# First two batches of a down projection by eight plain products, and weight-block sums formed by GpSimd in the up stage

## The edit

In the down stage the pair of batches 0 and 1 is no longer computed by the seven products but by eight: both batches by 2 x 2 weight blocks, with `o` split plainly (f16 of the integer, and the rest) by VectorE alone; its results go from PSUM straight onto the residual tile. Pairs 1 to 7 keep the seven products; the second pair begins with product 7 in place of product 1. In the gate stage the down weights are only quantised, in eight halves of 768 columns in place of twelve units of 512, and spilled as f32. In the up stage the queue reads a unit of them back every third chunk, and GpSimd forms the four sums, the f16 upper part and the lower part of all eight matrices in place. Some semaphore counts move by one pair (not shown).

```diff
# queue of SyncE, gate stage: load and spill
-            def load_item(t):
-                if t >= 2:
-                    sp.wait_ge(prep_lo, NG + t - 1)
-                if t >= NUH + 2:
-                    spill_unit(t - 2 - NUH)
-                    sp.wait_ge(wdn_out, 32 * (t - 1 - NUH))
...
+            def load_half(h):
+                s, cs, p = h // 2, slice(h % 2 * HS, (h % 2 + 1) * HS), h % 2
+                if h >= 2 and h < NUH + 2:
+                    sp.wait_ge(prep_lo, NG + h - 1)
+                if h >= NUH + 2:
+                    spill_half(h - 2)
+                    sp.wait_ge(wdn_out, 16 * (h - 1 - NUH))
+                sp.dma_start(prep[p][0], wtr[s][:, cs]).then_inc(prep_in[p], 16)
+                for dst, rows in ((prep[p][1], r_rows), (prep[p][2], s_rows)):
...
-            def spill_unit(d):
-                for n, src in enumerate((unit_hi[d % 2], unit_lo[d % 2])):
-                    sp.dma_start(wdn_scr[d][:, n * MC:(n + 1) * MC], src).then_inc(wdn_out, 16)
+            def spill_half(h):
+                sp.wait_ge(prep_w, NG + h + 1)
+                at = (h - NUH) * HS
+                sp.dma_start(wdn_scr[:, at:at + HS], prep[h % 2][0]).then_inc(wdn_out, 16)
+            def load_unit(d):
+                if d >= NU // 2:
+                    sp.wait_ge(split2_ok, 6)
+                wait(sp, unit_ok, d)
+                sp.dma_start(blocks_of(mats)[:, 0:7:2, :], blocks_of(wdn_scr[:, d * UC:(d + 1) * UC])).then_inc(wdn_in, 16)
# up stage, queue of SyncE
+            for n in range(NCH - 1):
+                up_chunk(n, n % 2, n // 2, n == NCH - 2)
+                if n % 3 == 0 and n // 3 < NU:
+                    load_unit(n // 3)
# GpSimd, up stage
+            def unit_sums(d):
+                hi, lo = [wd_unit[d][:, n * MC:(n + 1) * MC] for n in range(2)]
+                pool.wait_ge(wdn_in, 16 * d + 16)
+                nc.gpsimd.tensor_tensor(mat(1), mat(6), mat(0), ALU.add).then_inc(unit_s, 1)
+                nc.gpsimd.tensor_tensor(mat(5), mat(4), mat(6), ALU.subtract).then_inc(unit_s, 1)
+                pool.wait_ge(unit_s, 5 * d + 1)
+                nc.gpsimd.tensor_tensor(mat(3), mat(1), mat(4), ALU.subtract).then_inc(unit_s, 1)
+                pool.wait_ge(unit_s, 5 * d + 3)
+                nc.gpsimd.tensor_tensor(mat(7), mat(2), mat(3), ALU.subtract).then_inc(unit_s, 1)
+                pool.wait_ge(unit_s, 5 * d + 4)
+                nc.gpsimd.tensor_copy(hi, mats).then_inc(unit_s, 1)
+                pool.wait_ge(unit_s, 5 * d + 5)
+                nc.gpsimd.tensor_tensor(lo, mats, hi, ALU.subtract).then_inc(unit_ok, 1)
# VectorE, down stage
-            def whole_o(n, parts):
+            def plain_o(n, parts):
...
-                    link(V.tensor_scalar(hi, q, 1.0 / 64.0, 1536.0, ALU.mult, ALU.add))
-                    upper = V.tensor_scalar(hi, hi, 16.0, -24576.0, ALU.mult, ALU.add)
+                    upper = V.tensor_copy(hi, q)
...
-                    V.scalar_tensor_tensor(lo, q, 0.25, hi, ALU.mult, ALU.subtract).then_inc(e_split if at_end else e_first, 1)
+                    V.tensor_tensor(lo, q, hi, ALU.subtract).then_inc(e_split if at_end else e_first, 1)
...
+            def plain_result(kind):
+                bank = {"c11": z_bank, "c21": y_bank, "c12": w_bank, "c22": x_bank}[kind]
+                q = kinds.index(kind)
+                dve.wait_ge(x_moved[q], 16)
+                dve.wait_ge(e_mm, CPB if kind[2] == "1" else 2 * CPB)
+                V.scalar_tensor_tensor(xr[q], bank, k("cE"), xr[q], ALU.mult, ALU.add).then_inc(d_out, 1)
-            whole_o(0, halves)
-            whole_o(1, halves)
-            whole_o(2, [slice(0, CH)])
...
+            plain_o(0, halves)
+            for n in range(1, 6):
+                plain_o(n, [slice(0, CH)])
             quant_o(6)
...
# TensorE, down stage
+            def plain_chunk(u, c):
+                n, parts = 3 * u + c, halves if u == 0 and c == 0 else [slice(0, CH)]
+                banks = ((z_bank, "A11", "A12"), (y_bank, "A21", "A22")) if u == 0 else ((x_bank, "A21", "A22"), (w_bank, "A11", "A12"))
+                for kh in R2:
+                    if n == 0 and kh == 0:
+                        pe.wait_ge(e_first, 1)
+                    else:
+                        pe.wait_ge(e_split, n + 1)
+                    for bank, *left in banks:
+                        for g in R2:
+                            for j in R2:
+                                hi, lo = [wd(2 * c + j, g, left[kh], part) for part in R2]
+                                at = kh * CH // 2 + j * S
+                                mh, ml = [o_both(n)[:, part, at:at + S] for part in R2]
+                                first, end = c == 0 and kh == 0 and j == 0, c == CPB - 1 and kh == 1 and j == 1
+                                T.matmul(bank[:, g, :], hi, mh, start=first, stop=False)
+                                T.matmul(bank[:, g, :], hi, ml, start=False, stop=False)
+                                last = T.matmul(bank[:, g, :], lo, mh, start=False, stop=end)
+                last.then_inc(e_mm, 1)
...
-            for c in range(CPB):
-                down_step(0, 1, c)
-                down_step(0, 2, c)
-            whole_product(0, 7)
-            whole_product(0, 6)
-            whole_product(0, 5)
-            whole_product(0, 3)
+            for u in R2:
+                for c in range(CPB):
+                    plain_chunk(u, c)
             for i in range(1, B // 2):
-                whole_product(i - 1, 4)
-                whole_product(i, 1)
-                whole_product(i, 7)
+                if i > 1:
+                    whole_product(i - 1, 4)
+                    whole_product(i, 1)
+                    whole_product(i, 7)
+                else:
+                    whole_product(i, 7)
+                    whole_product(i, 1)
```

More of the change, by code:

```diff
@@ L40 @@
 UC = 4 * P
-MC = 7 * P
+MC = 8 * P
 NQ = 2 * B
@@ L117, in adaln_ffn, with mat @@
                 for p in R2]
[L118 to L121, removed]
+        mats = carve(hmem, 128000, MC, F32)
         def blocks_of(v):
             return v.rearrange("p (a c) -> p a c", c=P)
-        def mat(p, n):
-            return mats[p][:, n * P:(n + 1) * P]
+        def mat(n):
+            return mats[:, n * P:(n + 1) * P]
         nat = [[carve(hmem, at + p * 8192, 2048, F32) for p in R3] for at in (slot(11), 65536)]
@@ L209, in adaln_ffn @@
         carry = [mem3(wgf, 16384, 2, S), mem3(hmem, 114688, 2, S)]
-        wd_at = [77824 + 3584 * n for n in range(3)] + [102400 + 3584 * n for n in range(3)] + [3584 * n for n in range(6)]
-        wd_third = [carve(hmem, wd_at[n], m * 2 * MC, F16).rearrange("p (u c) -> p u c", u=m) for n, m in ((0, 3), (3, 3), (6, 6))]
-        wd_mat = {1: 4, 2: 2, 3: 6, 4: 0, 5: 1, 6: 3, 7: 5}
+        wd_at = [77824 + 4096 * n for n in range(3)] + [102400 + 4096 * n for n in range(3)] + [4096 * n for n in range(6)]
+        wd_unit = [carve(hmem, at, 2 * MC, F16) for at in wd_at]
+        wd_mat = {"A11": 4, "A12": 2, "A21": 6, "A22": 0, 1: 4, 2: 2, 3: 7, 4: 0, 5: 1, 6: 3, 7: 5}
         def wd(e, g, k_, part):
-            return carve(hmem, wd_at[2 * e + g] + part * 2 * MC + wd_mat[k_] * 2 * P, P, F16)
+            at = part * MC + wd_mat[k_] * P
+            return wd_unit[2 * e + g][:, at:at + P]
         psum = ctx.enter_context(nc.psum_tensor("psum", [P, 8, 512], F32))
@@ L228, in adaln_ffn @@
                  "gm gp gma gpa shg sg rg cq qf fsig fu fpos fm fma fsel sf rf cG sgn um uma shu su ru cu "
-                 "om oma sfu so ro cO cD gap nb near mg mh").split()
+                 "om oma sfu so ro cO cD cE gap nb near mg mh").split()
         def k(n, w=1):
@@ L282, in adaln_ffn @@
         quant_dve, quant_act = (0, 2, 6, 14), (1, 3, 7, 15, 13, 5, 12, 4, 8, 9, 10, 11)
[L283 to L292, removed]
+        halves_at = {12 + 3 * n + c: h for n in range(4) for c, h in enumerate(((4 * n,), (4 * n + 1, 4 * n + 2), (4 * n + 3,)))}
         def half_slice(w, h):
@@ L483, in _ @@
                     spill_scales()
[L484 to L487, removed]
+                    load_half(0)
+                    load_half(1)
+                for h in halves_at.get(n - 1, ()):
+                    load_half(h + 2)
                 if n > 0:
                     store_gate(n - 1, 0)
-                for t in late_items(n - 1):
-                    load_item(t + 2)
             store_gate(NSG - 2, 1)
-            for t in early_items(NSG - 2):
-                load_item(t + 2)
+            load_half(2 * NUH - 1)
             store_gate(NSG - 2, 0)
@@ L509, in _ @@
             sp.wait_ge(g_stored[1], 16 * NCH // 2)
-            for d in (NU - 2, NU - 1):
-                sp.wait_ge(prep_lo, NG + NUH + d + 1)
-                spill_unit(d)
+            for h in (2 * NUH - 2, 2 * NUH - 1):
+                spill_half(h)
             sp.wait_ge(flag_ok, 1)
@@ L533, in up_chunk @@
```

(154 more changed lines are left out.)

83 lines of the change are left out of this document (20 added, 63 removed).

## What the kernel has to compute

```python
def _L0_ffn_ref(x, w_gate, w_up, w_down):
    def act_qdq(x):                      # 16 bits, one scale for the whole tensor
        scale = jnp.maximum(jnp.max(jnp.abs(x)) / 32767.0, 1e-12)
        return jnp.clip(jnp.round(x / scale), -32768.0, 32767.0) * scale
    def lpbq_dequant(w):                 # 4 bits, one scale for 32 inputs
        wb = w.reshape(O, I // 32, 32)
        s = jnp.maximum(jnp.max(jnp.abs(wb), axis=-1, keepdims=True) / 7.0, 1e-12)
        return (jnp.clip(jnp.round(wb / s), -8.0, 7.0) * s).reshape(O, I)
    x = act_qdq(x)
    up = act_qdq(x @ lpbq_dequant(w_up).T)
    gate = act_qdq(x @ lpbq_dequant(w_gate).T)
    sig = fixed_qdq_u16(jax.nn.sigmoid(gate))
    gate = act_qdq(gate * sig)
    o = act_qdq(gate * up)
    return o @ lpbq_dequant(w_down).T

x = x + _L0_ffn_ref(_L0_cond_ref(x, itok_B_0_6, ...), w_gate, w_up, w_down)
```

## Baseline

| | before |
|---|---|
| time, median of 3 (lowest to highest) | 1715.59 us (1715.44 to 1718.83) |
| the profiled execution: its time, its span | 1715.87 us, 1714.1 us |
| PE busy, share of the span | 1625.3 us, 95% |
| DVE busy | 1383.1 us, 81% |
| ACT busy | 1002.0 us, 58% |
| POOL busy | 211.6 us, 12% |
| first and last start of a down matmul (L1838) | 1228.1 and 1709.9 us |

### One profiled run, no edit

One profiled execution on the slowest core, in us unless ns is written; L12 is line 12 of the kernel. 1 busy time (PEld: TensorE's weight loads), 2 busy tenths in 40 slices (PEclk: granted clock), 3 DMA queues, 4 the chain that ended last, 5 costly groups with the idle time before them and its releaser, 6 DMA issues.

```text
span 1714.1 us, 19940 instructions
## 1 busy us (share of the span) xinstructions
PE 1625.3 (95%) x7212; PEld 733.1 (43%) x7212; DVE 1383.1 (81%) x1510; ACT 1002.0 (58%) x794; POOL 211.6 (12%) x145
## 2 busy tenths in 40 slices
PE   8998989999999877999999999999876999999999
PEld 3444544444444333444444444444332444444444
DVE  4986788898889755698888888788788999989972
ACT  2565566323333232488778787787466866677640
POOL 1043000000011332100000000000011212121221
PEclk9999999999999998999999999999988999999999
DMA  9663403452567545787777777788864676557621
GB/s 361 210 230 108 151 6 143 172 204 116 168 210 213 166 155 202 253 322 254 256 252 256 253 258 245 250 279 301 314 231 182 247 271 268 222 210 305 258 74 49
DMA packets 111853, 369.62 MB, mean 216 GB/s; under 512 B 12642, under 2 KB 22418, under 8 KB 92322
## 3 DMA queue, kind: packets, MB, share of 16 engines
q1 hardware_dynamic: 103058, 351.87, 58.1%
q10 hardware_dynamic: 8720, 16.78, 2.6%
HBM read 220.08 MB, written 148.53 MB: 215 GB/s over the span
## 4 chain that ended last, share of the span: by engine, by line
PE 71%; DVE 12%; ACT 4%; issue 4%; DMA 4%; SPq 3%; POOL 1%; DVEq 0%; ACTq 0%; POOLq 0%
PE psum L1742 9%; PE psum L1743 9%; PE psum L1744 9%; PE psum L1838 6%; PE psum L1786 6%; PE psum L1787 6%; PE psum L1788 6%; PE psum L1839 6%; PE psum L1840 6%; PE psum L1663 3%; SPq L412 2%; PE psum L1650 2%; DVE wgs L1508 2%; DMA wdn_scr<-hmem 2%; POOL hmem L694 1%
## 5 line engine op out<-in xcount | busy, mean ns | idle before, releaser
L1742 PE MATMUL psum<-hmem 128*128 128x512 f16 x768 | 291.1, 379 | 0.0
L1744 PE MATMUL psum<-hmem 128*128 128x512 f16 x768 | 291.1, 379 | 0.0
L1743 PE MATMUL psum<-hmem 128*128 128x512 f16 x768 | 291.1, 379 | 0.0
L1786 PE MATMUL psum<-hmem,wgs 128*128 128x512 f16 x672 | 258.0, 384 | 29.3 <-DVE hmem L1285 14.9
L1838 PE MATMUL psum<-hmem 128*128 128x512 f16 x612 | 236.9, 387 | 36.0 <-DVE hmem L1566 19.2
L1787 PE MATMUL psum<-hmem,wgs 128*128 128x512 f16 x672 | 257.7, 383 | 0.0
L1788 PE MATMUL psum<-hmem,wgs 128*128 128x512 f16 x672 | 257.5, 383 | 0.0
L1839 PE MATMUL psum<-hmem 128*128 128x512 f16 x612 | 236.8, 387 | 0.0
L1840 PE MATMUL psum<-hmem 128*128 128x512 f16 x612 | 236.1, 386 | 0.0
L1415 DVE TENSOR_REDUCE umax<-hmem 128x2048 f32 (+1 forms) x47 | 107.4, 2286 | 60.2 <-ACT wgs L904 56.3
L1224 DVE CUSTOM_DVE_ANT_0 hmem<-psum,hmem 128x512 f32<-128x512 f32 x192 | 126.6, 685 | 30.3 <-PE psum L1788 28.9
(11 more groups left out here) (186 smaller groups left out, 2610.5 us busy)
## 6 DMA issues: line engine op xcount, KB each, us to landing
gate_scr<-hmem SPq DMA_DIRECT2D x48, 1024.0 KB, 4.8
hmem<-gate_scr SPq DMA_DIRECT2D x48, 1024.0 KB, 7.7
hmem<-up_scr SPq DMA_DIRECT2D x48, 1024.0 KB, 6.6
up_scr<-hmem SPq DMA_DIRECT2D x47, 1024.0 KB, 4.8
hmem<-xT_in SPq DMA_DIRECT2D x16, 1024.0 KB, 5.4
hmem<-x_in SPq DMA_DIRECT2D x16, 1024.0 KB, 6.4
wgs<-g_scr SPq DMA_DIRECT2D x32, 512.0 KB, 6.6
hmem<-xT_in SPq DMA_DIRECT2D x32, 512.0 KB, 4.2
```

Source lines behind the costliest of these rows:

```text
L1742: T.matmul(half[m % 2][:, o, :], hi, ah, start=(kt == 0), stop=False)
L1743: T.matmul(half[m % 2][:, o, :], hi, al, start=False, stop=False)
L1744: last = T.matmul(half[m % 2][:, o, :], lo, ah, start=False, stop=(kt == HK - 1))
L1786: T.matmul(bank[:, g, :], hi, mh, start=first, stop=False, skip_group_check=chained)
```

## Timing with the edit

Change in run time: -3.6%.

The changed kernel takes 1655.32 us (median of 4, 1654.52 to 1657.71) against 1716.68 us for the kernel before, measured beside it: ratio 0.9644, 95% interval 0.9627 to 0.966. The profiled execution has a span of 1652.7 us, TensorE 98% busy, against 1714.1 us and 95%.

The account below looks back on a forecast made before the run. TensorE was taken to bound the up stage and steady down stage, but not the head of the down stage or the end of the gate stage. 1715.6 - 28 - 18 + 2 = 1672 us, range 1652 to 1697.

Parts of the forecast that it names:

- Gate stage, forecast -18 us: End of gate stage: eight rounds of load, quantise and spill replace twelve, saving 18 us.
- the guess that half of the 36 us lost would return: End of gate stage, 560 to 700 us: half of TensorE's 36 us loss expected back, -18 us.
- GpSimd's and ScalarE's steps, which the forecast named beside the count: Gate stage: rounds go without these engines' steps, named with eight rounds for twelve in the joint -18 us.
- Down stage, forecast -28 us: Head of down stage: 7.8 us of extra matmuls, most of a 42 us loss vanishes, 6 left; net -28 us.
- 6 us for the slow start: Head of down stage: 6 of the 42 us loss left for the slow start and the step into the second pair.
- The reason as I gave it: Head of down stage: each split chunk feeds 48 matmuls (10.4 us) at once, without combinations or GpSimd's padding between.
- Up stage, forecast +2 us: Up stage: VectorE, 83% busy under a full TensorE, shares with GpSimd's added work; charged only +2 us.
- my estimate was 80: Up stage: GpSimd's four sums, copy and subtraction for each of twelve units, estimated at some 80 us in all.
- The way to slower that I named: VectorE stays the down head's limit (+8 us), spills still gate loads, sharing costs 6 us: 1730 us; chance of slower 0.04.

Follow-up runs that it names:

- the best order tried: Changed kernel with twelve rounds of 512 columns in place of eight of 768, both rounds of a step ahead of the store of gate results: 1671.67 us.
- the old split alone: Changed kernel, eight products kept, first pair's six chunks split by quantising, two scalings for the upper part and a fused multiply and subtract: 1660.3 us.

## Review

### Why the prediction was right, and which term was too small

The forecast was 1672 us, 1652 to 1697; the kernel takes 1655.3 us. Direction, places and mechanisms held; the saving, 44 us, was forecast too small by 17 us, and nearly all of that is one term.

The main cause of the 61 us is two stalls of TensorE that the change removes: 36 us at the end of the gate stage (27 idle, some 9 through a lower granted clock, 0.94 in the mean against 1.00), where VectorE waited 45.1 us for scale rows behind a queue that spilled and reloaded weight units and now waits 3.9 us, and 25 us at the head of the down stage, where TensorE waited for VectorE's sums and results. With only the weights path changed the kernel took 1680 us, 37 less than before; the eight products give the other 25.

**Gate stage, forecast -18 us, measured -36 us.** The step that failed is the guess that half of the 36 us lost would return; all of it did. I counted rounds (one round spills a finished weight unit and loads the next) and did not ask what a step, 84 matmuls, can hold. The queue does one thing after the other: a round is 4.7 us until the spill has landed and 4.1 us of issues, and in a step the queue also stands until VectorE has used what was loaded. With twelve rounds, two a step, a step took 22.7 us in the best order tried and 25.9 us in the kernel before (means of four), above the 18.2 us of matmuls, so every step lost the difference. With eight rounds most steps have one, the loop fits under the matmuls (18.1 us a step), and the loss does not halve but ends. Runs: twelve rounds in place of eight cost 16.4 us; twelve with the old order, the second quantisation behind the last quadrant and its reload behind the store, cost 27 us. The remaining 8 us of the gate stage (473.0 before, 464.8 with twelve rounds in the old order) lie with what a round held: sums, upper and lower part, and two f16 spills of 448 KB together in place of one of 256 KB. These were not separated; GpSimd's and ScalarE's steps, which the forecast named beside the count, stand in these 8 us and not in the other 28, so they were the smaller part. A chain of 6.0 us on GpSimd put into each of the eight rounds cost 5.8 us; ScalarE's step was not tried by itself.

**Down stage, forecast -28 us, measured -25.3 us.** The sum was right: 36 more matmuls (7.8 us) against a loss that fell from 42 to 10 us in the first 115 us, where the forecast had left 6 us for the slow start. What carries it is when VectorE comes to the second pair's first sum of activations. Before, that was 95.4 us after the first down matmul, and behind the sum stood the result, still in PSUM, for which TensorE waited longest, 15.5 us. After, it is 59.5 us after the first down matmul, and the sum is ready 1.4 us before TensorE needs it, since the 288 matmuls of the first pair last 62.4 us. In the timelines, before (L1557 sums and L1566 results on VectorE, then TensorE):

```profile
1322.27 1.28 DVE L1566 SCALAR_TENSOR_TENSOR hmem<-psum,K,hmem 128x1024 f32<-128x1024 f32 x1
1323.47 3.48 DVE L1557 TENSOR_TENSOR hmem<-hmem 128x2048 f16<-128x2048 f16 x3
...
1329.14 1.27 DVE L1566 SCALAR_TENSOR_TENSOR hmem<-psum,K,hmem 128x1024 f32<-128x1024 f32 x1
...
1330.56 0.59 PE L1838 MATMUL psum<-hmem 128*128 128x512 f16 x1 [15.55 <-DVE hmem L1566]
```

and after, the first sum of the second pair (L1537) and the first matmul that needs a later one:

```profile
1251.51 1.22 DVE L1537 TENSOR_TENSOR hmem<-hmem 128x2048 f16<-128x2048 f16 x1
...
1258.52 0.39 PE L1836 MATMUL psum<-hmem 128*128 128x512 f16 x1 [1.63 <-DVE hmem L1537]
```

The reason as I gave it, that 48 matmuls on each chunk cover VectorE, is half of it. With the old split alone, some 11 us more of VectorE, the down stage took 3.5 us more. The margin is thin: with the old split and the twelve sums put back as work that nobody reads, TensorE's matmuls unchanged, the kernel took 1673.7 us, and 17.5 us of the down stage's 25.3 came back. So most of the gain is VectorE's 25 us of work that the eight products do not need. The other 8 us were not separated: in that run the first pair's matmuls still never wait for a sum, and ScalarE and GpSimd still have none of their steps for the first pair's split and results.

**Up stage, forecast +2 us, measured -0.4 us.** GpSimd worked 72.3 us there (my estimate was 80), and VectorE's busy time grew by 10.2 us, from 413.1 to 423.3 us. TensorE stayed busy for all of 497 us, so the 17% of the stage in which VectorE had been idle took it up.

**The way to slower that I named** read VectorE's 97.8 busy us in the first 115 us as a limit that would stay. VectorE is as busy now, 97.7 us, but in the same time it prepares work for 482 matmuls instead of 338. A busy share says that an engine works, not how much of the next engine's work it releases.

### What to carry to other kernels

Where a serial queue and an in-order engine feed each other once a step, add up what the loop holds (landing of the spill, issues, the engine's part) and compare it with the step of the engine that bounds: here a loop that fell below it gave back the whole loss, and a forecast by a share of the loss came out at half. At the head of a stage more work on the bounding engine can be the cheaper choice (7.8 us of matmuls for 33 us of stalls here), if it needs fewer operands from the engine that lags; check when the first operand of the following work is ready against how long the extra work lasts. Judge a feeding engine by what it releases, not by its busy share.

### What the runs showed of the hardware

Issue time of the queue counted: nine DMA issues took 4.1 us in each round, next to 4.7 us for a spill to land. The Trainium skill ("DMA: Bandwidth & Descriptors", "Issuing engines are not separate DMA queues") says that starting DMAs from several engines only saves the time to initiate them, usually small beside the transfer. For one transfer the trace agrees: four issues took 1.82 us, 0.46 us each, a tenth of a landing. Nine in a row in one queue add up to nearly a landing; no run spread the issues over engines.

GpSimd's work in the up stage lengthened some instructions of VectorE and not others. Groups by shape in the up stage before (busy us, mean ns):

```profile
L1415 DVE TENSOR_REDUCE umax<-hmem 128x2048 f32 x36 | 82.3, 2286 | 56.3 <-ACT wgs L904 56.3
L1376 DVE TENSOR_SCALAR hmem<-wgs 128x2048 uint16<-128x2048 f32 x48 | 58.8, 1224 | 11.2 <-ACT wgs L884 11.2
...
L1419 DVE CUSTOM_DVE_ANT_0 wgs<-hmem,wgs 128x2048 f32<-128x2048 int16 x24 | 54.7, 2281 | 0.0
```

and after:

```profile
L1395 DVE TENSOR_REDUCE umax<-hmem 128x2048 f32 x36 | 82.3, 2286 | 47.5 <-ACT wgs L892 47.5
L1356 DVE TENSOR_SCALAR hmem<-wgs 128x2048 uint16<-128x2048 f32 x48 | 63.7, 1327 | 10.2 <-ACT wgs L872 10.2
L1399 DVE CUSTOM_DVE_ANT_0 wgs<-hmem,wgs 128x2048 f32<-128x2048 int16 x24 | 57.9, 2411 | 0.0
```

The reduction of one tensor keeps its 2286 ns; the multiply and reduce of two tensors grows from 2281 to 2411 ns, and the conversion to 16 bits, which runs at almost double rate (1224 ns for as many columns), from 1224 to 1327 ns. The Trainium skill ("SBUF — State Buffer", "SBUF: two separate sides") says that VectorE and GpSimd share one pair of ports, taken by VectorE's two-port modes and, against a GpSimd instruction that reads SBUF, by its instructions with two SBUF inputs, and that the loser waits for the whole instruction. The trace agrees. The means grow by single instructions that begin while GpSimd is in one of its own: here a multiply and reduce that begins 1.27 us into a subtraction of GpSimd takes 3.02 us in place of 2.28, and the 0.74 us more is about what was left of the subtraction (0.86 us).

```profile
852.31 2.13 POOL L652 TENSOR_TENSOR hmem<-hmem 128x1024 f16<-128x1024 f32 x1
853.58 3.02 DVE L1399 CUSTOM_DVE_ANT_0 wgs<-hmem,wgs 128x2048 f32<-128x2048 int16 x1
```

So the form alone doesn't decide: the quantisation (L1409 before, L1389 after), also of two tensors, kept its mean in one group (2351 and 2352 ns) and went from 2351 to 2379 ns in the other, by one instruction of 3.00 us. In all, 10.2 us more of VectorE beside 72.3 us of GpSimd is what it cost.
